# Value bias and mask spread over the partitions by products with all 128 rows, behind twenty zero products

**Trace summary.** The page is one execution under the profiler, slowest core; times in us unless marked ns, Lnnn a source line. Parts: engine busy times, 40 slices in busy tenths (PEclk is TensorE's granted clock), DMA queues, the critical chain, the costliest instruction groups (busy, mean ns, idle before and its releaser), DMA issues.

```text
span 153.0 us, 2760 instructions; the slowest of 8 cores (151.2 to 153.0 us)
## 1 busy us (share of the span) xinstructions
PE 144.9 (95%) x1047; PEld 117.5 (77%) x1047; DVE 99.5 (65%) x245; ACT 76.7 (50%) x194; POOL 31.7 (21%) x54
## 2 busy tenths in 40 slices
PE   7999999999998999999999799999899999999991
PEld 5288888687776789898877699999469356888890
DVE  0684674788595275966765664558999993357712
ACT  3331453785584478977765983171300942019510
POOL 2000000000038000000002004900998778000000
PEclk9999999999999999999999999999999999999999
DMA  5999999999985289999999400000000000000001
GB/s 144 247 311 307 347 336 345 340 328 241 271 292 248 113 298 326 327 317 321 325 347 334 143 2 4 0 2 0 0 4 0 0 0 0 4 0 0 0 0 54
DMA packets 4886, 25.57 MB, mean 167 GB/s; under 512 B 660, under 2 KB 989, under 8 KB 2442
## 3 DMA queue, kind: packets, MB, share of 16 engines
q1 hardware_dynamic: 4870, 25.40, 51.5%
q10 hardware_dynamic: 4, 0.00, 0.0%
HBM read 25.20 MB, written 0.20 MB: 166 GB/s over the span
## 4 chain that ended last, share of the span: by engine, by line
PE 79%; DVE 7%; ACT 4%; POOL 4%; DMA 2%; issue 1%; ACTq 0%; DVEq 0%
PE PS L610 10%; PE PS L553 9%; PE PS L387 8%; PE PS L367 6%; PE PS L368 6%; PE PS L369 6%; POOL arena L1285 3%; PE PS L458 3%; PE PS L661 3%; PE PS L750 3%; PE PS L670 3%; PE PS L495 3%; PE PS L647 2%; PE PS L593 2%; PE PS L425 2%; DMA arena<-in_mask 2%
## 5 line engine op out<-in xcount | busy, mean ns | idle before, releaser
L553 PEld LDWEIGHTS PS<-arena 128*128 128x128 f32 x128 | 16.3, 191 | 1.7 <-issue 0.4
L1285 POOL TENSOR_TENSOR arena<-arena 128x400 f32<-128x400 f32 x15 | 15.3, 1041 | 10.1 <-ACT arena L933 7.3
L553 PE MATMUL PS<-arena 128*128 128x100 f32 x128 | 16.2, 273 | 0.2 <-DVE arena L1070 0.2
L610 PE MATMUL PS<-arena 128*128 128x100 f32 x128 | 15.9, 275 | 0.3 <-POOL arena L1272 0.3
L610 PEld LDWEIGHTS PS<-arena 128*128 128x128 f32 x128 | 15.5, 191 | 0.7 <-issue 0.6
L1165 DVE TENSOR_TENSOR_SCAN arena<-PS,arena 128x400 f32<-128x400 f32 x16 | 15.5, 972 | 0.0
L374 PE MATMUL PS<-arena 128*128 128x128 f32 x84 | 12.2, 293 | 1.0 <-POOL arena L1236 1.0
L374 PEld LDWEIGHTS PS<-arena 128*128 128x128 f32 x84 | 11.3, 204 | 2.0 <-POOL arena L1236 1.0
L803 ACT ACTIVATE arena<-arena 100x461 f32<-100x461 f32 x16 | 10.7, 673 | 3.8 <-DVE arena L1015 3.8
L1245 POOL TENSOR_TENSOR arena<-arena 100x512 f32<-100x512 f32 x2 | 2.5, 1269 | 43.4 <-DMA arena<-in_mlp_b 43.4
L1083 DVE TENSOR_TENSOR down_w_lo<-arena,down_w_hi 128x512 fp32r<-128x512 f32 x16 | 11.0, 686 | 0.5 <-ACT down_w_hi L858 0.4
(11 more groups left out here) (190 smaller groups left out, 314.9 us busy)
## 6 DMA issues: line engine op xcount, KB each, us to landing
arena<-in_up_w SPq DMA_DIRECT2D x4, 1024.0 KB, 21.3
arena<-in_down_w SPq DMA_DIRECT2D x4, 1024.0 KB, 21.7
arena<-in_hk SPq DMA_DIRECT2D x4, 488.0 KB, 7.2
arena<-in_mix_w SPq DMA_DIRECT2D x1, 1280.0 KB, 7.0
arena<-in_v_w SPq DMA_DIRECT2D x1, 1024.0 KB, 11.5
arena<-in_q_w SPq DMA_DIRECT2D x2, 512.0 KB, 12.9
arena<-in_out_w SPq DMA_DIRECT2D x1, 1024.0 KB, 10.2
arena<-in_Wv SPq DMA_DIRECT2D x1, 1024.0 KB, 10.3
```

The costliest lines, as they stand in the source:

```text
L553: mm = pe.matmul(PS[:, UP_BANKS + j % 4, 0:T], up_w[:, j // UP_TILES, k, (j % UP_TILES) * P:(j % UP_TILES + 1) * P], normed[:, k, :], star ...
L610: mm = pe.matmul(PS[:, PROJ_BANK[f], m * T:(m + 1) * T], l1_w[name][:, k, m * P:(m + 1) * P], xf[f][:, k, :], start=(k == 0), stop=(k == K ...
L1285: pool.tensor_tensor(Z[:, t, :, :], Z[:, t, :, :], r32, ALU.mult).then_inc(p_pool, 1)
```

**Old kernel.**

| what | before |
|---|---|
| median of 3 runs | 154.69 us (154.57 to 155.3) |
| profiled execution | 154.84 us, span 153.0 us on its slowest core |
| spans of the 8 cores | 151.2 to 153.0 us |
| TensorE busy | 144.9 us (95%) |
| share of the chain that ended last | PE 79%, DVE 7%, ACT 4%, POOL 4%, DMA 2% |
| TensorE busy, first 3 us | 2.01 us |
| TensorE busy, 7.00 to 11.80 us | 4.80 us |
| VectorE busy, 7.00 to 11.80 us | 4.00 us |

**Task.**

```python
h = concatenate([ctx, x], axis=1)               # 361 + 100 rows, 512 wide
q = (x @ q_w + q_b)
kv = h @ kv_w + kv_b                            # keys and values, 16 heads of 32
attn = einsum('bkhd,bnhd->bhkn', q, kmat) / 32
attn = where(full_mask, attn, -inf)             # mask of 361, then 100 ones
attn = softmax(attn); y = attn @ v @ out_w + out_b + x
x = mlp(rmsnorm(y)) + x
x = rwkv_block(x, state=ctx)                    # layer 1
```

**Modification.** The rows of ones, of the mask and of the bias become tiles with 128 rows. The tile of ones is 1.0 in every row. VectorE clears the tiles of bias and mask at the start, and the load of the bias and VectorE's mask operation then write row 0 of them, so that the product with all 128 rows sums one row and 127 zeros. The load of the bias waits for the clearing and is issued behind that of the mask. The calls of `keep_warm` ahead of the two products go from 4 to 10 products (20 instructions). One memset leaves GpSimd, and a wait count on `start_set` goes from 6 to 5 with it.

```diff
--- before.py
+++ after.py
@@ -163,9 +163,9 @@
         q2 = pair("q", KT, T)
         S = place(4, NKEY)
         warm = S[:, 0, 0:P]
-        ones_row = S[0:1, 0, P:2 * P]
-        mask_row = S[0:1, 1, :]
-        v_bias_row = S.rearrange("p a b -> p (a b)")[0:1, 2 * NKEY:2 * NKEY + C]
+        ones = S[:, 0, P:2 * P]
+        mask_rows = S[:, 1, :]
+        v_bias_rows = S.rearrange("p a b -> p (a b)")[:, 2 * NKEY:2 * NKEY + C]
         mask_in, v_bias, mask_add = place(NCTX), place(C), place(NKEY)
         rinv_wide = [place(P) for _ in range(NG)]
         rinv_T = [place(T) for _ in range(NG)]
@@ -286,7 +286,8 @@
         down_in = [sem(f"down_w{piece}_in") for piece in range(MT // DOWN_TILES)]
         c_in, rest_in, m_in, v_in, vb_in, ow_in = sems(
             "vectors_in", "consts_in", "mask_in", "v_w_in", "v_bias_in", "out_w_in")
-        mask_row_done, row_spread, v_bias_done = sems("mask_row_ready", "rows_spread", "v_bias_ready")
+        rows_cleared, mask_row_done, row_spread, v_bias_done = sems(
+            "rows_cleared", "mask_row_ready", "rows_spread", "v_bias_ready")
         L1W = [("mix_w1", mix_w1), ("mix_w2", mix_w2), ("dec_w1", dec_w1), ("dec_w2", dec_w2)] + list(l1_w.items())
         l1_in = {n: sem(f"{n}_in") for n, _ in L1W}
         start_set, kw_hi, kw_lo, h_hi, h_lo, vw_hi, vw_lo = sems(
@@ -374,12 +375,12 @@
                     pe.matmul(PS[:, b, 0:P], w, w, start=True, stop=True)
 
             pe.wait_ge(start_set, 1)
-            keep_warm(4, 7, warm)
+            keep_warm(10, 7, warm)
             pe.wait_ge(start_set, 2)
             pe.wait_ge(vb_in, 16)
-            pe.matmul(PS[:, ROW_BANKS[0], :], ones_row, v_bias_row, start=True, stop=True).then_inc(row_spread, 1)
+            pe.matmul(PS[:, ROW_BANKS[0], :], ones, v_bias_rows, start=True, stop=True).then_inc(row_spread, 1)
             pe.wait_ge(mask_row_done, 1)
-            pe.matmul(PS[0:T, ROW_BANKS[1], 0:NKEY], ones_row[:, 0:T], mask_row, start=True, stop=True).then_inc(row_spread, 1)
+            pe.matmul(PS[0:T, ROW_BANKS[1], 0:NKEY], ones[:, 0:T], mask_rows, start=True, stop=True).then_inc(row_spread, 1)
 
             def keys(k, part_w, part_h, tiles=range(KT)):
 
@@ -777,8 +778,9 @@
                 spare[0] += 1
                 act.activation(act_spare[:, spare[0]:spare[0] + 1], act_spare[:, 0:1], function)
 
-            act.dma_start(v_bias_row, d["v_b"]).then_inc(vb_in, 16)
             act.dma_start(mask_in[0:1, :].bitcast(I32), d["mask"]).then_inc(m_in, 16)
+            act.wait_ge(rows_cleared, 1)
+            act.dma_start(v_bias_rows[0:1, :], d["v_b"]).then_inc(vb_in, 16)
             for k in range(KT):
                 act.wait_ge(hk_in[k], 16)
                 act.copy(h2[0][:, k, :], h_raw[:, k, :]).then_inc(h_hi, 1)
@@ -833,7 +835,7 @@
             turned(3, 2)
             rinv_copy(2)
             rinv_copy(3)
-            act.wait_ge(start_set, 6)
+            act.wait_ge(start_set, 5)
             load_table(ACT.Sqrt)
 
             for half in range(2):
@@ -960,9 +962,11 @@
         @block.vector
         def _(dve):
 
+            dve.memset(v_bias_rows, 0.0).then_inc(rows_cleared, 1)
+            dve.memset(mask_rows, 0.0).then_inc(rows_cleared, 1)
             dve.wait_ge(m_in, 16)
-            dve.wait_ge(start_set, 3)
-            dve.tensor_scalar(mask_row[:, 0:NCTX], mask_in[0:1, :].bitcast(I32), 0.0, -BIG,
+            dve.wait_ge(rows_cleared, 2)
+            dve.tensor_scalar(mask_rows[0:1, 0:NCTX], mask_in[0:1, :].bitcast(I32), 0.0, -BIG,
                               ALU.is_equal, ALU.mult).then_inc(mask_row_done, 1)
             for k in range(KT):
                 dve.wait_ge(hk_in[k], 16)
@@ -1234,8 +1238,7 @@
         @block.gpsimd
         def _(pool):
             pool.memset(warm, 0.0).then_inc(start_set, 1)
-            pool.memset(ones_row, 1.0).then_inc(start_set, 1)
-            pool.memset(mask_row[:, NCTX:NKEY], 0.0).then_inc(start_set, 1)
+            pool.memset(ones, 1.0).then_inc(start_set, 1)
             pool.memset(act_spare, 0.0).then_inc(start_set, 1)
             pool.memset(eps[:, 0:1], EPS_RMS).then_inc(start_set, 1)
             pool.memset(eps[:, 1:2], EPS_LN).then_inc(start_set, 1)
```

**Predicted.** TensorE was taken to bound the start: keys start 1.1 us later, but their twelve groups at 0.84 us end at about 18.2 instead of 19.7 us. Sum -1.5 us, nearly all staying: 153.2 us, range 152.2 to 154.7.

**After the run.** Run time went down by 1.0%.

The kernel after took 153.63 us (median of 6 runs, 152.66 to 155.38) against 154.75 us before (154.5 to 155.35). The medians are 1.1 us apart. An unedited second measurement gave 0.990 again (0.987 to 0.994). All times and ratios of the later series leave out executions of 170.0 to 172.4 us with a granted clock of 0.83 on two cores or more (4 of 7 of the kernel after and 12 of 18 of its first three variants, the profiled one with 26 zero instructions among them, but none of 25 of the kernel before beside them and none of 4 of the variant with both parts undone), and what brings them is open.

What follows compares the result with a forecast made beforehand.

Steps and rivals of the forecast that it cites:

- The cause: Key products at the start: TensorE's low level made four take 1.74 us against 0.98; one-row products were the gap.
- When the level comes: TensorE at the start: upper level five microseconds after dense work begins at 0.99 us, so at about 6.1 us.
- The zero instructions: Ahead of bias and mask products: twelve more at 0.26 us each add 3.1 us, ending at 6.2 us.
- The two spreading products: Bias and mask products before the keys: about 1.04 and 0.93 us, half of 2.07 and 1.85; keys start about 8.1 us.
- The bias load: Input of the bias product: its later issue hides behind the zero products.
- The split of the value weights: Ahead of the value products: it ends at 17.95 us, in time for the keys' end at about 18.2 us.
- The strongest way to be slower: Zero products don't count as activity: keys start at 10.1 instead of 7.0 us, about 156.5 us; slower overall had chance 0.07.

Runs made afterwards that it cites:

- first three variants: Kernel after with one edit each: both spreading products one-row again, 158.4 us; eight zero instructions, 155.71 and 155.80 us; 26 zero instructions, 152.93, 153.48 and 154.18 us.
- the variant with both parts undone: Kernel after with one-row spreading products and eight zero instructions again, keeping the clearing and the moved loads: 157.12 us, ratio 1.013 to the kernel before.
- the second profile: Profile from measuring the unedited kernel after a second time: 152.91, 153.57 and 153.69 us, ratio 0.990 to the kernel before.

**Why the prediction was right.**

The prediction was 153.2 us (152.2 to 154.7), a gain of 1.5 us. Measured were 153.63 us, 1.1 us less than before by the medians, and 1.6 us less by the ratio of 0.990. The main cause of the gain: TensorE's clock reaches its upper level (2.4 GHz) ahead of the first key product, instead of 3 to 6 us into them. From the first key product to the first value product the cores take 10.4 to 10.8 us and not 11.5 to 13.0, and this goes through to the end unchanged. The mechanism was forecast rightly; that the total came so close is in part luck, as terms of the sum were off in both directions.

- The cause. The prediction read the lower level from key products at 1.74 us for four against 0.98, and took the one-row products as the gap in dense work that kept the level down. That was right, and it was shown by putting the one-row products back alone, with the twenty zero instructions in place: 158.4 us in one execution, with TensorE busy without a break from 1.0 us and the upper level only at 13 to 14 us on two cores. With full-row products but eight zero instructions the kernel took 155.7 us. With the loads in their new order, only both together give the gain; neither part was run with the loads in their old order, where TensorE would not have had to wait for the bias. The Trainium skill's page "TensorE: Matmul & The Clock Gate", section "What's actually happening", says that "the default state is throttled, and activity releases the throttle". The trace agrees as to the order of things; but the kernel before, never idle for more than 0.5 us from 1.0 us on, was not released until 9.5 to 13 us: busy time with one-row products did not release it here.
- When the level comes. The prediction said five microseconds after dense work begins, at 6.1 us. On the eight cores of the first profile it came between about 4 us (twenty zero instructions in 3.84 us) and 6 us, on seven of them. The eighth was late, at 9 to 10 us.
- The zero instructions. They were put at 0.26 us each and their end at 6.2 us, by dividing 2.07 us by eight. But 8, 20 and 26 of them took 2.08, 4.64 and 5.92 us at the lower level: 0.21 us each and 0.37 us once. Twenty ended by 5.63 us, 0.6 us earlier than forecast.
- The two spreading products. They were put at 1.04 and 0.93 us one behind the other. They took 1.10 and 0.93 us, but these lengths overlap: on the first core of the profile the keys start at 7.07 us, 1.35 us after the bias product. With this and the shorter zero instructions the keys started at 7.0 to 7.6 us on seven cores, and not at 8.1.
- The bias load. The prediction said that its later issue hides behind the zero instructions. This step failed: the load landed at up to 6.8 us, and TensorE stood idle for 0.2 to 1.3 us ahead of the bias product on 11 of the 16 cores of two profiles. Taken alone, the moved loads and the clearing cost 2.1 us (157.12 us). In the kernel after most of it is covered, because the zero instructions fill the time and the level rises meanwhile. This took back a part of what the shorter terms gave: keys ended at 17.5 to 18.1 us on seven cores, against 18.2 predicted.
- The slowest of eight. The prediction took one core for all. In the first profile one core in eight missed the early level and ended 2.6 us behind the next (153.1 against 150.5 us). It had waited 0.93 us for the bias with its level not yet up, but in the second profile another core, whose zero instructions took as long (4.63 against 4.64 us), waited 1.27 us and was not late, so the cause is open. The execution with the late core took 155.38 us and the best 152.66; the median lies between.
- The split of the value weights was said to be in time. It was on most cores; on two of eight in the second profile the value products waited 0.23 and 0.35 us for it. It is the next bound of this stage on these cores.
- The strongest way to be slower, that zero products don't count as activity, did not come: the level rose while TensorE had multiplied nothing but zeros (3.84 us for twenty instructions against 4.64). Its price of 156.5 us does not follow from its own terms either: keys that start 3.1 us later, with as long a slow stretch in them as before, would give about 157.8 us.

**What to carry to other kernels.**

Filler products served here only with products of all rows behind them, up to the real work: two products of one row between filler and work undid the gain. Look at the same shape's duration on every core, as the slowest core sets the time and the moment at which the level rises differs from core to core by some three microseconds. When a load is moved to make room for such a trick, price the move by itself: here it cost 2.1 us alone, more than the whole change gained.

**What the runs showed of the hardware.**

- With one-row products behind zero instructions TensorE stayed at its lower level though they followed each other without a break (upper level at 13 to 14 us on two cores, busy from 1.0 us on), and a level that was up was lost: on one core after 1.92 us of idle time and during the first one-row product, on another with no idle time at all, where the granted clock went from 1.00 to 0.50 at about 8.3 us, 1.2 us after the first key product behind them had begun, and came back at about 11.8 us. With full-row products behind them, idle times of up to 1.07 us did not lose a level that was up.
- Products of zeros by zeros raise the level (3.84 us for twenty instructions against 4.64).
- The time from the start of dense work to the upper level ranged from about 3 us (key products of the kernel before, and zero instructions on one core of the kernel after) to about 6 us (26 zero instructions, all at the lower level).
- The granted clock reads 1.00 in the first microseconds, at either level; it shows 0.50 only after a level that was up has fallen.
- A 2 KB load, issued at 1.43 us, while another queue issued four loads of 488 KB from 0.74 us on, landed 3.2 to 5.9 us later (the bias products that waited for it began at 4.8 to 7.5 us); issued at 0.73 us it was there by 3.4 us on the core that waited longest for it.
